# Eight batches of attention on one core: y of batches 0 to 6 as three rounded products, with loads and orders rearranged

## The chip, the cores and the metric

The kernel runs on one NeuronCore of a Trainium2 chip. The metric is the device time of one execution in microseconds (us), here the median of three executions; lower is better.

## The reference, cut to what matters

x has eight batches of 256 positions with 128 channels. Two blocks follow each other, and each adds to its input.

```python
# block 1: group norm (32 groups of 4 channels), full attention over the 256 positions, output product
h = group_norm(x, gn_scale, gn_bias)
q, k, v = conv1x1(h, wq, bq), conv1x1(h, wk, bk), conv1x1(h, wv, bv)
scores = jnp.einsum('bqc,bkc->bqk', q, k) * c ** (-0.5)
attn = jax.nn.softmax(scores, axis=-1)
x1 = conv1x1(jnp.einsum('bqk,bkc->bqc', attn, v), wo, bo) + x
# block 2: linear attention with 8 heads of 16 channels
q, k, v = split(x1 @ w_qkv + b_qkv)
q = softmax(q, over the 16 channels of a head);  k = softmax(k, over the 256 positions)
context = jnp.einsum('nelk,neld->nekd', k, v)
out = jnp.einsum('nekd,nelk->neld', context, q) @ w_out + b_out
return x1 + out * sigmoid(gamma) + beta
```

## The kernel before, in words

Everything is held channels by positions: a batch of x is one tile of 128 partitions (channels) by 256 positions, and no loop is left; each engine runs a list of steps written out by hand, one list per engine, and every step that needs another engine's result waits on a counting semaphore.

*Loads and stores.* SyncE's queue issues x of batches 0 to 7, then `vo_s` (the value and output weights of block 1) and `one_s` (the weights of block 2), and later a store for each batch behind its last sum. ScalarE's queue issues `qk_s`, the vectors with the query and key weights.

*Block 1.* VectorE takes statistics of each channel (`channel_stats`), spreads them (`spread_stats`), TensorE adds them over the groups (`gather`), VectorE aggregates (`group_stats`), GpSimd raises the variance to -1/2 (`set_rstd`) and VectorE writes hT (`h_norm`). STAT_SETS says which batches share a spread and a gather. Query and key weights are one matrix A, so that a batch has the products u = A h (`u_product`) and scores = u h (`s_product`), and value and output weights are one matrix `wvo` (`val_product`). Then come the largest score of a row (`s_max`, VectorE), the exponentials (`s_exp`, ScalarE), reciprocal and normalisation (`s_recip` on VectorE, `normal_probs` on GpSimd), transposes on TensorE (`p_transposes`), their copy (`pT_copy`, ScalarE), `att_product`, and x1 (`x1_sum`, VectorE).

*Block 2.* `v_product`, `q_product` and `kT_product` on TensorE, for two batches at a time where a call has a second argument 2; k's maximum, exponential, transposes and copy (`k_max`, `k_exp_t`, `k_transposes`, `k_copy`); q's bias, transpose in 32 by 32 blocks, maxima, shift, exponential, sums, reciprocal, normalisation and transpose back (`q_bias`, `q_turn`, `q_maxima`, `q_shift`, `q_exp`, `q_sums`, `q_recip`, `q_normal`, `q_turn_back`), which go round ScalarE, VectorE and GpSimd; the context (`ctx_product`, masked to the heads by `ctx_mask`), the small matrix m (`m_product`, scaled by 1 over k's sum in `m_copy`), y (`y_product`) and the last sum (`y_sum`, VectorE) into `y_all`, where `x1_plus_bias` has put x1 and the bias.

*Two kinds of product.* A product of float32 operands is two records in the profile. `split_product` (L980 to L983) writes each operand as a rounded part (hi, type float32r) and the rest (lo), and adds three products of such parts: hi hi, hi lo, lo hi. Batches in PLAIN take u and the scores in full precision, the others as split products, for which ScalarE rounds (`h_high`, `u_high`) and VectorE or GpSimd subtracts (`h_low`, `u_low`). q and k of block 2 are split products of x1T_hi and x1T_lo; values, attention, v, context, m and y are in full precision.

Of the kernel before, what the change touches and what calls it, by code (L numbers as in the profile page):

```python
# [21 lines left out]
def build(nc, xT, w_qk, w_vo, w_one, yT):  # L22
# [8 lines left out]
    PLAIN = [0]  # L31
    STAT_SETS = [(0, 1), (1, 3), (3, 5), (5, 8)]
    EPS_SETS = [0]
    BQ_SET = len(STAT_SETS)

    with ExitStack() as ctx:
# [42 lines left out]
        uT = sb("uT", [P, B, L])  # L79
# [18 lines left out]
        m_s = sb("m_s", [P, B, C])  # L98
        y_all = sb("y_all", [P, B, L])
# [3 lines left out]
        AB_PS = 3  # L103
        WVO_PS = 7
        VB_PS = 0
        YB_PS = 7
        GR_PS = 2
        GATHER_PS = [0, 4, 5, 5]
        U_PS = [6, 4, 6, 7, 5, 1, 1, 4]
        S_PS = [1, 3, 4, 2, 7, 5, 2, 1]  # L110
        VAL_PS = [2, 0, 3, 6, 2, 7, 4, 5]
        ATT_PS = [0, 6, 0, 3, 0, 6, 5, 4]
        KT_PS = [4, 0, 7, 0, 6, 0, 1, 4]
        QT_PS = [6, 0, 1, 0, 4, 0, 3, 5]
        V_PS = [5, 0, 0, 0, 2, 0, 7, 5]
        KTR_PS = [3, 0, 0, 0, 6, 0, 6, 3]
        CTX_PS = [6, 3, 0, 3, 4, 0, 2, 7]
        M_PS = [3, 1, 6, 2, 1, 3, 6, 0]
        Y_PS = [7, 0, 2, 5, 4, 5, 3, 7]
# [38 lines left out]
        eps_ready, half_ready, ident_ready, groups_ready, heads_ready, bq_ready = (sem(n) for n in ("eps_ready", "half_ready", "ident_ready", "groups_ready", "heads_ready", "bq_ready"))  # L158
        sig_plus, a_lo_ready, rstd_ready, h_lo_ready_pool, pn_ready, w1_lo_ready = (sem(n) for n in ("sig_plus", "a_lo_ready", "rstd_ready", "h_lo_ready_pool", "pn_ready", "w1_lo_ready"))
        x1T_lo_ready_pool, qsh_ready_pool, q_ready, x1b_ready_pool, sig_exp, a_ready = (sem(n) for n in ("x1T_lo_ready_pool", "qsh_ready_pool", "q_ready", "x1b_ready_pool", "sig_exp", "a_ready"))  # L160
        a_hi_ready, u_ready, wvo_ready, wvo_plain_ready, h_hi_ready, val_ready_act = (sem(n) for n in ("a_hi_ready", "u_ready", "wvo_ready", "wvo_plain_ready", "h_hi_ready", "val_ready_act"))
        probs_ready, u_hi_ready, pT_ready, x1T_hi_ready_act, qb_ready, kexp_ready = (sem(n) for n in ("probs_ready", "u_hi_ready", "pT_ready", "x1T_hi_ready_act", "qb_ready", "kexp_ready"))
        k_ready, qexp_ready, v_ready, m_ready_act, place_ready, stats_ready = (sem(n) for n in ("k_ready", "qexp_ready", "v_ready", "m_ready_act", "place_ready", "stats_ready"))
        spread_ready, sig_ready, a_scaled_ready, mv_ready, a_bias_ready, h_ready = (sem(n) for n in ("spread_ready", "sig_ready", "a_scaled_ready", "mv_ready", "a_bias_ready", "h_ready"))
        veps_ready, smax_ready, val_ready_dve, h_lo_ready_dve, s_inv_ready, w1_hi_ready = (sem(n) for n in ("veps_ready", "smax_ready", "val_ready_dve", "h_lo_ready_dve", "s_inv_ready", "w1_hi_ready"))
        u_lo_ready, v_bias_ready, x1T_ready, x1T_hi_ready_dve, x1T_lo_ready_dve, kmax_ready = (sem(n) for n in ("u_lo_ready", "v_bias_ready", "x1T_ready", "x1T_hi_ready_dve", "x1T_lo_ready_dve", "kmax_ready"))
        qt_ready, qmax_ready, kinv_ready, qsum_ready, qinv_ready, ctx_ready = (sem(n) for n in ("qt_ready", "qmax_ready", "kinv_ready", "qsum_ready", "qinv_ready", "ctx_ready"))
        qT_ready, m_ready_dve, y_bias0_ready, y_bias_ready, x1b_ready_dve, qsh_ready_dve = (sem(n) for n in ("qT_ready", "m_ready_dve", "y_bias0_ready", "y_bias_ready", "x1b_ready_dve", "qsh_ready_dve"))
        y_ready, eps_done, a_done, gr_done, gather_done, a_bias_done = (sem(n) for n in ("y_ready", "eps_done", "a_done", "gr_done", "gather_done", "a_bias_done"))
        u_done, wvo_done, s_done, val_done, v_bias_done, pT_done = (sem(n) for n in ("u_done", "wvo_done", "s_done", "val_done", "v_bias_done", "pT_done"))  # L170
        att_done, kT_done, qT_done, ktr_done, v_done, ctx_done = (sem(n) for n in ("att_done", "kT_done", "qT_done", "ktr_done", "v_done", "ctx_done"))
        m_done, y_bias_done, y_done = (sem(n) for n in ("m_done", "y_bias_done", "y_done"))
# [4 lines left out]
        @block.sync  # L177
        def _(sp):
            def load_x(b):
                sp.dma_start(xT_all[:, b, :], xT[b]).then_inc(x_in[b], 16)  # L180

            def load_vo():
                sp.dma_start(vo_s[:, :], w_vo).then_inc(vo_in, 16)

            def load_one():
                sp.dma_start(one_s[:, :], w_one).then_inc(one_in, 16)

            def store(b):
# [12 lines left out]
            sp.wait_ge(y_ready, 1)  # L201
            store(3)
            sp.wait_ge(y_ready, 2)
            store(0)
            sp.wait_ge(y_ready, 3)
            store(1)
            sp.wait_ge(y_ready, 4)
            store(2)
            sp.wait_ge(y_ready, 5)
            store(5)  # L210
            sp.wait_ge(y_ready, 6)
            store(4)
            sp.wait_ge(y_ready, 7)
            store(7)
            sp.wait_ge(y_ready, 8)
            store(6)
            sp.wait_ge(stored, 16 * B)

        @block.gpsimd
        def _(pool):  # L220
# [10 lines left out]

            def make_eps():
# [3 lines left out]

            def make_half():
                pool.memset(neg_half[:, :], -0.5).then_inc(half_ready, 1)
# [12 lines left out]
            def make_heads():  # L251
                pool.memset(same_head[:, :], 1.0).then_inc(pool_set, 1)
                squares(same_head, HD, 5, heads_ready)

            def scale_bq():
                pool.wait_ge(spread_set, 1)
                pool.tensor_scalar(spread[:, BQ_SET, 0:1], vec(BQ), SCALE, None, ALU.mult).then_inc(bq_ready, 1)

# [9 lines left out]

            def h_low(b):
# [51 lines left out]
            pool.wait_ge(h_hi_ready, 4)  # L321
            h_low(4)
# [955 lines left out]
```

## Time and profile before

| | before |
|---|---|
| median of 3 runs | 56.83 us (56.73 to 56.84) |
| the profiled execution | 56.7 us, its span 55.0 us |
| granted TensorE clock | 1.00 of full speed |
| TensorE busy | 50.0 us, 91% |
| VectorE busy | 45.8 us, 83% |
| ScalarE busy | 38.9 us, 71% |
| GpSimd busy | 35.3 us, 64% |
| data read and written | 1.58 MB and 1.05 MB |

PE is TensorE, DVE is VectorE, ACT is ScalarE, POOL is GpSimd, SPq is the queue of SyncE. Times count from the start of the span. A step's busy time runs to the end of its last write, and the next step of the same engine may start before that; what a step costs an engine that is full is the distance from its start to the next start.

### The profile page before, as it was taken

Reading aid. Unit: us, or ns where it says so; the run is one execution under the profiler, and the core shown is the slowest. Engines: PE = TensorE matmul, PEld = TensorE weight load, DVE = VectorE, ACT = ScalarE, POOL = GpSimd, SP = SyncE. Lnnn points to the kernel's source line nnn. Section 1 sums busy time; section 2 is a strip of 40 time slices with the busy share of each in tenths; the row PEclk is TensorE's granted clock in tenths of the full one; section 3 lists DMA queues with packets and bytes.
Section 4 is the critical chain, followed back from the end, with each engine's and each line's share of the span. In section 5 each row is a group of like instructions: output and inputs, shape, how many; then the busy total and the mean of one; then the engine's idle time right before and its main releaser. Section 6 shows DMA issues by size and latency. Waiting matters only on the chain.

```text
span 55.0 us, 1049 instructions
## 1 busy us (share of the span) xinstructions
PE 50.0 (91%) x342; PEld 45.9 (84%) x342; DVE 45.8 (83%) x134; ACT 38.9 (71%) x117; POOL 35.3 (64%) x58
## 2 busy tenths in 40 slices
PE   4979488999999999999999999999999999999900
PEld 4959248999999999888988999998989999999500
DVE  2436999999799774899984999999999999999640
ACT  1912208999299999995999859996973959965300
POOL 5784619849927789987049559049979999733000
PEclk9999999999999999999999999999999999999999
DMA  0688960000000000000000000000000141120253
GB/s 0 125 236 283 265 233 7 0 0 0 0 18 0 0 0 6 0 0 0 0 0 0 0 0 12 0 0 0 0 0 0 54 136 61 34 95 0 101 180 107
DMA packets 2741, 2.69 MB, mean 49 GB/s; under 512 B 304, under 2 KB 2608, under 8 KB 2736
## 3 DMA queue, kind: packets, MB, share of 16 engines
q1 hardware_dynamic: 2592, 2.49, 14.7%
q10 hardware_dynamic: 144, 0.14, 0.8%
q8 instruction: 2, 0.03, 0.2%
q14 instruction: 3, 0.02, 0.1%
HBM read 1.58 MB, written 1.05 MB: 48 GB/s over the span
## 4 chain that ended last, share of the span: by engine, by line
PE 79%; DMA 7%; SPq 6%; DVE 2%; issue 1%
PE bank L1040 13%; PE bank L981 8%; PE bank L982 8%; PE bank L983 8%; DMA vo_s<-in_w_vo 7%; PE bank L1063 7%; PE bank L1024 6%; PE bank L1058 6%; PE bank L1034 6%; SPq L180 6%; PE bank L1074 6%; PE bank L1068 3%; PE bank L1053 3%; PE bank L1016 2%; DVE y_all L716 2%; PE bank L1010 1%
## 5 line engine op out<-in xcount | busy, mean ns | idle before, releaser
L274 POOL TENSOR_TENSOR probs<-probs,s_inv 128x512 f32<-128x512 f32 x8 | 8.7, 1090 | 2.9 <-DVE s_inv L649 2.9
L408 ACT ACTIVATE probs<-bank,neg_smax 128x256 f32<-128x256 f32 x16 | 7.5, 485 | 1.2 <-DVE neg_smax L639 1.2
L1040 PE MATMUL bank<-probsT,vals 128*128 128x256 f32 x32 | 8.1, 381 | 0.0
L289 POOL TENSOR_TENSOR q<-q,q_inv 128x512 f32<-128x512 f32 (+1 forms) x5 | 4.4, 886 | 4.0 <-DVE q_inv L690 4.0
L639 DVE TENSOR_REDUCE neg_smax<-bank 128x2 f32<-128x512 f32 x8 | 5.4, 681 | 1.2 <-PE bank L983 1.2
L1040 PEld LDWEIGHTS bank<-probsT,vals 128*128 128x128 f32 x32 | 5.7, 190 | 0.6
L285 POOL TENSOR_TENSOR q<-q,q_max 128x512 f32<-128x512 f32 (+1 forms) x4 | 3.4, 843 | 2.6 <-DVE q_max L681 2.6
L416 ACT ACTIVATE probsT<-bank 128x512 f32<-128x512 f32 x8 | 4.9, 614 | 0.0
L1063 PE MATMUL bank<-k_exp,v 128*128 128x128 f32 x32 | 4.8, 279 | 0.0
L1034 PE MATMUL bank<-ident,probs 128*128 128x128 f32 x32 | 4.8, 272 | 0.0
L663 DVE SCALAR_TENSOR_TENSOR x1T<-bank,v_bias,xT_all 128x256 f32<-128x256 f32 x8 | 3.8, 478 | 1.0 <-PE bank L1040 1.0
L293 POOL TENSOR_TENSOR y_all<-x1T,y_bias 128x256 f32<-128x256 f32 x7 | 4.7, 685 | 0.0
L1074 PE MATMUL bank<-qT,m_s 128*128 128x256 f32 x16 | 4.6, 385 | 0.0
L281 POOL TENSOR_TENSOR x1T_lo<-x1T,x1T_hi 128x256 fp32r<-128x256 f32 x5 | 3.7, 730 | 1.1 <-ACT x1T_hi L419 1.1
L981 PE MATMUL bank<-hT_hi,uT_hi 128*128 128x256 f32 x14 | 4.3, 305 | 0.0
L1063 PEld LDWEIGHTS bank<-k_exp,v 128*128 128x128 f32 x32 | 4.2, 191 | 0.1
L1024 PE MATMUL bank<-wvo,hT 128*128 128x128 f32 x32 | 4.2, 275 | 0.0
L1058 PE MATMUL bank<-one_s,x1T 128*128 128x128 f32 x32 | 4.2, 275 | 0.0
L981 PE MATMUL bank<-x1T_hi,w_hi 128*128 128x512 f32 (+1 forms) x10 | 4.2, 421 | 0.0
L422 ACT ACTIVATE qc<-bank,qk_s 128x512 f32<-128x512 f32 (+1 forms) x5 | 3.1, 614 | 1.6 <-PE bank L983 1.6
L604 DVE BATCH_NORM_STATS2 stats<-xT_all 128x6 f32<-128x256 f32 x8 | 3.2, 402 | 1.2 <-DMA xT_all<-in_x 1.2
L716 DVE SCALAR_TENSOR_TENSOR y_all<-bank,sig,y_all 128x256 f32<-128x256 f32 x8 | 3.8, 480 | 0.5 <-PE bank L1074 0.4
(121 smaller groups left out, 163.6 us busy)
## 6 DMA issues: line engine op xcount, KB each, us to landing
xT_all<-in_x SPq DMA_DIRECT2D x8, 128.0 KB, 3.4
out_y<-y_all SPq DMA_DIRECT2D x8, 128.0 KB, 1.7
one_s<-in_w_one SPq DMA_DIRECT2D x1, 256.0 KB, 4.0
qk_s<-in_w_qk ACTq DMA_DIRECT2D x1, 134.0 KB, 3.0
vo_s<-in_w_vo SPq DMA_DIRECT2D x1, 128.0 KB, 3.8
```

The source lines that it names most:

```text
L274: pool.tensor_tensor(probs[:, b, :, :], probs[:, b, :, :], s_inv[:, b, :].unsqueeze(2).to_broadcast([P, J, L]), ALU.mult).then_inc(pn_read ...
L408: e = act.activation(probs[:, b, j, :], full(S_PS[b])[:, j, :], ACT.Exp, bias=neg_smax[:, b, j:j + 1], accum_out=s_sum[:, b, j:j + 1])
L416: act.activation(probsT[:, b, :, :], full(S_PS[b]), ACT.Copy).then_inc(pT_ready, 1)
L639: dve.tensor_reduce(neg_smax[:, b, :], full(S_PS[b]), AX_X, ALU.max, negate=True).then_inc(smax_ready, 1)
L716: dve.scalar_tensor_tensor(out=y_all[:, b, :], in0=wide(Y_PS[b]), scalar=sig[:, :], in1=y_all[:, b, :], op0=ALU.mult, op1=ALU.add).then_in ...
L981: pe.matmul(out_ps, w_hi, m_hi, start=True, stop=False)
L1024: m = pe.matmul(pairs(VAL_PS[b])[:, j, :], hT[:, b, j * P:(j + 1) * P], wvo[:, :], start=True, stop=True)
L1034: t = pe.transpose(full(S_PS[b])[:, k, j * P:(j + 1) * P], probs[:, b, j, k * P:(k + 1) * P], ident[:, :])
L1040: m = pe.matmul(wide(ATT_PS[b]), vals[:, b, k, :], probsT[:, b, k, :], start=(k == 0), stop=(k == J - 1))
L1058: m = pe.matmul(blocks(V_PS[b], n)[:, i, :], several(x1T, b, n)[:, i * P:(i + 1) * P], w1_v, start=True, stop=True)
L1063: m = pe.matmul(square(CTX_PS[b]), v1[:, b, j * C:(j + 1) * C], k_exp[:, b, j * C:(j + 1) * C], start=(j == 0), stop=(j == J - 1))
L1074: pe.matmul(wide(Y_PS[b]), m_s[:, b, :], qT[:, b, :], start=True, stop=True).then_inc(y_done, 1)
```

## The change

It does the following.

1. Loads: one queue, SyncE's, in the order x of batch 0, `qk_s`, x of batch 1, `vo_s`, x of batches 2 to 7, `one_s`. ScalarE's queue issues nothing.
2. PLAIN is [0, 1] instead of [0]; STAT_SETS is (0), (1), (2, 3), (4 to 7) instead of (0), (1, 2), (3, 4), (5 to 7).
3. y of batches 0 to 6 is a split product of m and of the transposed q. ScalarE rounds both (`m_high`, which takes the place of `m_copy`, and `qT_high`), VectorE subtracts for m (`m_low`), GpSimd for the transposed q (`qT_low`; batch 0 on VectorE). The parts of q are written over x1T_hi and x1T_lo. Batch 7 keeps its full precision.
4. Steps go to other engines: the normalisation of batch 2, the copy of probsT of batch 7, the copy of v of batches 0 and 1, `wvo_copy`, `scale_bq` and three `h_high` to VectorE; `w1_high`, a value copy to ScalarE; the shift of q of batches 4 and 5 to GpSimd.
5. The lists of all engines are in another order, and the products lie in other PSUM banks. The batches go through block 1 in the order 0, 1, 3, 2, 4, 5, 6, 7 or close to it, and the y products come in the order 0, 1, 3, 4, 7, 6, 2, 5.

The core of the diff (bank numbers, names of semaphores and moved definitions left out):

```diff
-    PLAIN = [0]
-    STAT_SETS = [(0, 1), (1, 3), (3, 5), (5, 8)]
+    PLAIN = [0, 1]
+    STAT_SETS = [(0, 1), (1, 2), (2, 4), (4, 8)]
+    Y_SPLIT = [0, 1, 2, 3, 4, 5, 6]
...
             load_x(0)
+            sp.dma_start(qk_s[:, :], w_qk).then_inc(qk_in, 16)
             load_x(1)
+            load_vo()
             load_x(2)
...
-            load_vo()
             load_one()
...
+            def qT_low(b):
+                pool.tensor_tensor(x1T_lo[:, b, :], qT[:, b, :], x1T_hi[:, b, :].bitcast(F32), ALU.subtract).then_inc(qT_lo_ready_pool, 1)
...
+            def qT_high(b):
+                act.activation(x1T_hi[:, b, :], qT[:, b, :], ACT.Copy).then_inc(qT_hi_ready, 1)
+            def m_high(b):
+                act.activation(m_hi[:, b, :], square(M_PS[b]), ACT.Copy, scale=k_inv[:, b:b + 1]).then_inc(m_hi_ready, 1)
...
+            def m_low(b):
+                dve.scalar_tensor_tensor(out=m_lo[:, b, :], in0=square(M_PS[b]), scalar=k_inv[:, b:b + 1],
+                                         in1=m_hi[:, b, :].bitcast(F32), op0=ALU.mult, op1=ALU.subtract).then_inc(m_lo_ready, 1)
...
             def y_product(b):
-                pe.matmul(wide(Y_PS[b]), m_s[:, b, :], qT[:, b, :], start=True, stop=True).then_inc(y_done, 1)
+                if b in Y_SPLIT:
+                    m = split_product(wide(Y_PS[b]), m_hi[:, b, :], m_lo[:, b, :], x1T_hi[:, b, :], x1T_lo[:, b, :])
+                else:
+                    m = pe.matmul(wide(Y_PS[b]), m_s[:, b, :], qT[:, b, :], start=True, stop=True)
+                m.then_inc(y_done, 1)
```

The new order of VectorE from its sums of q of batches 0 and 1 on, waits left out:

```
q_sums(0,2) s_max(6) q_recip(0,2) s_max(7) x1_sum(5) s_recip(6) x1T_high(4) k_max(2,2) q_turn_back(0,2)
s_recip(7) x1T_low(5) q_turn(2,2) k_recip(2,2) k_max(0,2) q_maxima(2,2) x1T_low(4) pT_copy(7) x1_sum(6)
qT_low(0) k_recip(0,2) x1_plus_bias(6) q_sums(2,2) x1_sum(7) q_recip(2,2) q_turn(4,2) k_max(4,2)
q_maxima(4,2) ctx_mask(1) q_turn_back(2,2) ctx_mask(0) k_max(6) q_turn(6) k_recip(4,2) k_max(7)
q_sums(4,2) ctx_mask(2) q_recip(4,2) ctx_mask(3) m_low(0) q_maxima(6) k_recip(7) m_low(1) q_turn(7)
q_turn_back(4,2) q_maxima(7) y_sum(0) ctx_mask(7) y_sum(1) q_sums(6) m_low(3) k_recip(6) q_recip(6)
q_sums(7) ctx_mask(4) q_recip(7) y_sum(3) q_turn_back(6) ctx_mask(6) m_low(4) q_turn_back(7) m_low(2)
ctx_mask(5) m_low(6) y_sum(4) y_sum(7) m_low(5) y_sum(2) y_sum(6) y_sum(5)
```

GpSimd's list ends with `q_shift(7) qT_low(4) qT_low(5) q_normal(6) q_normal(7) qT_low(6)`, ScalarE's with `m_copy(7) m_high(4) qT_high(6) m_high(6) m_high(5)`.

## Rows read from the trace of the kernel before

**Rows 1.** The page's busy times by engine (busy us, share of the span, instructions)

```profile
PE 50.0 (91%) x342; PEld 45.9 (84%) x342; DVE 45.8 (83%) x134; ACT 38.9 (71%) x117; POOL 35.3 (64%) x58
```

**Rows 2.** The chain of waits in order of time: start us, length us, what

```profile
4.54 3.81 DMA vo_s<-in_w_vo
...
33.28 0.12 PE bank L981
...
39.78 0.43 PE bank L1074 x2
...
51.86 0.92 DVE y_all L716 x2
```

**Rows 3.** Busy times by stretch, 35 to 45 us: engines, clock, DMA share, GB/s

```profile
35.00:45.00 10.00, 10.00 (x71) 9.30 (x71) 9.82 (x26) 7.81 (x23) 8.02 (x12) 1.00 0.06 22
```

**Rows 4.** Timeline of the start: start us, length us, engine, line, operation, tiles, count

```profile
0.79 3.71 SPq L180 DMA_DIRECT2D xT_all<-in_x  x8
...
5.19 0.35 DVE L617 SCALAR_TENSOR_TENSOR a_full<-bank,qk_s,a_plain 128x128 f32<-128x128 f32 x1
...
5.46 0.42 DVE L604 BATCH_NORM_STATS2 stats<-xT_all 128x6 f32<-128x256 f32 x1
...
6.37 0.58 POOL L267 TENSOR_TENSOR rstd<-mv,neg_half 128x1 f32<-128x1 f32 x1
...
6.99 0.41 DVE L631 TENSOR_SCALAR hT<-xT_all,mv,rstd 128x256 f32<-128x256 f32 x1
```

**Rows 5.** The transfers by line: engine, operation, count, size, median us from issue to landing

```profile
xT_all<-in_x SPq DMA_DIRECT2D x8, 128.0 KB, 3.4
```

**Rows 6.** Timeline of VectorE, 32 to 34 us: wide steps back to back

```profile
32.22 0.63 DVE L681 TENSOR_REDUCE q_max<-q 128x32 f32<-128x512 f32 x1
32.77 0.68 DVE L674 TENSOR_REDUCE neg_kmax<-bank 128x2 f32<-128x512 f32 x1
33.36 0.28 DVE L693 TENSOR_TENSOR ctxT<-bank,same_head 128x128 f32<-128x128 f32 x1
33.55 0.71 DVE L696 STREAM_TRANSPOSE qT<-q 128x512 f32<-128x512 f32 x1
34.18 0.66 DVE L639 TENSOR_REDUCE neg_smax<-bank 128x2 f32<-128x512 f32 x1
```

**Rows 7.** Timeline of VectorE, 45.6 to 47.4 us: steps of one batch back to back

```profile
45.63 0.45 DVE L678 STREAM_TRANSPOSE q<-qc 128x256 f32<-128x256 f32 x1
46.00 0.39 DVE L674 TENSOR_REDUCE neg_kmax<-bank 128x1 f32<-128x256 f32 x1
46.31 0.40 DVE L681 TENSOR_REDUCE q_max<-q 128x16 f32<-128x256 f32 x1
46.63 0.15 DVE L684 RECIPROCAL k_inv<-k_sum 128x1 f32<-128x1 f32 x1
46.70 0.40 DVE L687 TENSOR_REDUCE q_sum<-q 128x16 f32<-128x256 f32 x1
47.03 0.48 DVE L716 SCALAR_TENSOR_TENSOR y_all<-bank,sig,y_all 128x256 f32<-128x256 f32 x1
47.43 0.24 DVE L690 RECIPROCAL q_inv<-q_sum 128x16 f32<-128x16 f32 x1
```

**Rows 8.** Groups by line and shape: busy us, mean ns of one, idle before

```profile
L281 POOL TENSOR_TENSOR x1T_lo<-x1T,x1T_hi 128x256 fp32r<-128x256 f32 x5 | 3.7, 730 | 1.1 <-ACT x1T_hi L419 1.1
...
L712 DVE TENSOR_TENSOR q<-q,q_max 128x512 f32<-128x512 f32 x1 | 0.7, 723 | 0.0
...
L617 DVE SCALAR_TENSOR_TENSOR a_full<-bank,qk_s,a_plain 128x128 f32<-128x128 f32 x1 | 0.4, 351 | 0.1
```

**Rows 9.** Timeline of GpSimd and VectorE, 23.5 to 26 us

```profile
23.55 1.07 POOL L274 TENSOR_TENSOR probs<-probs,s_inv 128x512 f32<-128x512 f32 x1 [0.30 <-DVE s_inv L649]
...
24.25 0.65 DVE L670 TENSOR_TENSOR x1T_lo<-x1T,x1T_hi 128x256 fp32r<-128x256 f32 x1
...
25.82 0.41 DVE L670 TENSOR_TENSOR x1T_lo<-x1T,x1T_hi 128x256 fp32r<-128x256 f32 x1
```

More of the change, by code:

```diff
@@ L378, in _ @@
             q_normal(7)
+            pool.wait_ge(qT_hi_ready, 7)
+            qT_low(6)
         @block.scalar
@@ L585, in _ @@
+            qT_high(4)
+            act.wait_ge(qsh_ready, 4)
+            q_exp(6)
+            act.wait_ge(qsh_ready, 5)
             q_exp(7)
@@ L692, in ctx_mask, with k_recip, pT_copy, qT_low @@
+            def k_recip(b, n=1):
+                dve.reciprocal(k_inv[:, b:b + n], k_sum[:, b:b + n]).then_inc(kinv_ready, 1)
+            def pT_copy(b):
+                dve.tensor_copy(probsT[:, b, :, :], full(S_PS[b])).then_inc(pT_ready_dve, 1)
+            def qT_low(b):
+                dve.tensor_tensor(x1T_lo[:, b, :], qT[:, b, :], x1T_hi[:, b, :].bitcast(F32), ALU.subtract).then_inc(qT_lo_ready_dve, 1)
             def ctx_mask(b):
                 dve.tensor_tensor(ctxT[:, b, :], square(CTX_PS[b]), same_head[:, :], ALU.mult).then_inc(ctx_ready, 1)
-            def q_turn_back(b, n=1):
-                dve.transpose(several(qT, b, n), several(q, b, n)).then_inc(qT_ready, 1)
@@ L818, in _ @@
+            val_copy(4)
+            dve.wait_ge(h_hi_ready_dve, 2)
+            h_low(5)
+            dve.wait_ge(probs_ready, 4)
+            s_recip(2)
+            dve.wait_ge(u_hi_ready, 3)
+            u_low(4)
+            dve.wait_ge(att_done, 2)
+            x1_sum(1)
+            dve.wait_ge(s_inv_ready, 4)
+            normal_probs(2)
+            dve.wait_ge(u_hi_ready, 4)
+            u_low(5)
+            h_norm(6)
             dve.wait_ge(s_done, 5)
             s_max(4)
-            dve.wait_ge(u_hi_ready, 5)
@@ L835, in _ @@
             s_recip(5)
-            dve.wait_ge(x1T_hi_ready_dve, 1)
-            x1T_low(2)
-            dve.wait_ge(u_hi_ready, 6)
-            u_low(6)
-            dve.wait_ge(kT_done, 1)
-            k_max(0, 2)
-            dve.wait_ge(x1T_hi_ready_act, 3)
-            x1T_low(3)
+            dve.wait_ge(h_ready, 8)
+            h_high(7)
             dve.wait_ge(qb_ready, 1)
             q_turn(0, 2)
+            dve.wait_ge(att_done, 4)
+            x1_sum(2)
+            dve.wait_ge(qt_ready, 1)
@@ L846, in _ @@
+            q_maxima(0, 2)
+            x1_plus_bias(3)
+            dve.wait_ge(u_hi_ready, 5)
+            u_low(6)
+            dve.wait_ge(att_done, 5)
+            x1_sum(4)
+            x1T_high(3)
+            dve.wait_ge(u_hi_ready, 6)
+            u_low(7)
+            dve.wait_ge(qexp_ready, 1)
+            q_sums(0, 2)
             dve.wait_ge(s_done, 7)
             s_max(6)
-            dve.wait_ge(qt_ready, 1)
-            q_maxima(0, 2)
-            dve.wait_ge(att_done, 5)
-            x1_sum(4)
@@ new lines, in _ @@
+            k_recip(2, 2)
+            dve.wait_ge(kT_done, 2)
+            k_max(0, 2)
+            dve.wait_ge(qt_ready, 2)
+            q_maxima(2, 2)
+            x1T_low(4)
+            dve.wait_ge(pT_done, 8)
+            pT_copy(7)
+            dve.wait_ge(att_done, 7)
+            x1_sum(6)
+            dve.wait_ge(qT_hi_ready, 2)
+            qT_low(0)
+            dve.wait_ge(kexp_ready, 2)
+            k_recip(0, 2)
+            dve.wait_ge(x1T_ready, 7)
+            x1_plus_bias(6)
@@ L870, in _ @@
+            dve.wait_ge(qexp_ready, 2)
+            q_sums(2, 2)
+            dve.wait_ge(att_done, 8)
+            x1_sum(7)
+            dve.wait_ge(qsum_ready, 2)
+            q_recip(2, 2)
+            dve.wait_ge(qb_ready, 3)
+            q_turn(4, 2)
+            dve.wait_ge(kT_done, 3)
+            k_max(4, 2)
+            dve.wait_ge(qt_ready, 3)
+            q_maxima(4, 2)
             dve.wait_ge(ctx_done, 1)
             ctx_mask(1)
-            dve.wait_ge(q_ready, 1)
-            q_turn_back(0, 2)
@@ L1007, in u_product, with v_bias_product, val_product @@
                 m.then_inc(u_done, 1)
-            def wvo_product():
-                pe.matmul(square(WVO_PS), wvT, wo, start=True, stop=True).then_inc(wvo_done, 1)
+            def v_bias_product():
+                pe.matmul(square(VB_PS), wvo_plain[:, :], vec_from(GNB), start=True, stop=False)
+                pe.matmul(square(VB_PS), wo, vec_from(BV), start=False, stop=True).then_inc(v_bias_done, 1)
+            def val_product(b):
+                for j in range(J):
+                    m = pe.matmul(pairs(VAL_PS[b])[:, j, :], hT[:, b, j * P:(j + 1) * P], wvo[:, :], start=True, stop=True)
+                m.then_inc(val_done, 1)
             def s_product(b):
@@ L1020, in s_product, with y_bias_product @@
                 m.then_inc(s_done, 1)
[L1022 to L1029 removed]
+            def y_bias_product():
+                pe.matmul(square(YB_PS), wout, vec_from(BV1), start=True, stop=True).then_inc(y_bias_done, 1)
             def p_transposes(b):
@@ L1054, in k_transposes @@
                 t.then_inc(ktr_done, 1)
-            def v_product(b, n=1):
-                for i in range(n * J):
-                    m = pe.matmul(blocks(V_PS[b], n)[:, i, :], several(x1T, b, n)[:, i * P:(i + 1) * P], w1_v, start=True, stop=True)
-                m.then_inc(v_done, 1)
             def ctx_product(b):
```

999 lines of the change are left out of this document (491 added, 508 removed).

## The prediction

> **What bounds the kernel now.** I read the page's busy shares first: TensorE is busy 91% of the span and VectorE 83% [rows 1]. The chain of waits then says which of them sets the end. From 0.8 to 8.35 us it runs through the input queue to the landing of the value weights, and from there it lies on TensorE, matmul behind matmul, until the last two sums on VectorE end at 51.86 + 0.92 = 52.78 us [rows 2]. So TensorE has no gap that matters between 8.4 and 51.9 us. The busy table by stretch shows that VectorE is no spare engine: between 35 and 45 us it is busy 9.82 of 10 us [rows 3]. Its busy time is 45.8 us [rows 1]; less about 1 us of setup before the first statistics, that is 44.8 us between 3.6 and 52.78, a stretch of 49.2, so 4.4 us of idle time is all it has, spread in small waits. The change takes work from the first bound and gives it to the second. My forecast rests on that.
>
> **The start.** Eight loads of x take 3.71 us to issue [rows 4], 0.47 us each, and land 3.4 us (median) after issue [rows 5]. The change puts the first weights second in this queue (they went out on ScalarE's queue beside x of batch 0) and the value weights fourth: issued near 0.8 + 3 x 0.47 = 2.2, landed near 5.6 instead of 8.35. That wait is gone from the path. What is late next is batch 0's normalisation: the scaled matrix at 5.19, the power on GpSimd at 6.37 to 6.95, hT at 6.99 to 7.40, then the first u product [rows 4]. The packed weights may land 0.3 us sooner or later: issued 0.4 later, but no longer sharing the engines. I take 0.1 later. Scaling bq, moved from GpSimd to VectorE, puts a wait for these weights ahead of batch 0's spread, and so ahead of its gather; both are still done by 5.3, when the scaled matrix is. ScalarE's queue loses one issue, for which nothing waits. In the new order VectorE also takes the statistics of batches 2 and 3 ahead of hT of batch 0; those loads are issued fifth and sixth, near 2.7 and 3.1, and land near 6.1 and 6.5 by the median. With 0.4 us for the last statistics and 0.2 for spreading them, hT still starts between 7.0 and 7.3. So the first u product starts near 7.5 us, much as now, bounds 7.3 to 7.8; but TensorE is now full from there on, where before it stood waiting until 8.39.
>
> **TensorE's work.** Two records of a full-precision 256-column product take 0.43 us, one rounded product 0.12 [rows 2]; a 128-column record costs half as much as a 256-column one, 0.11. So y as three rounded products costs 0.35 for 0.43: seven times 0.08 is 0.57 us less. Batch 1 plain costs back 0.08 for u and, with two halves of 0.43 against six products of 0.12, 0.17 for the scores. Net 0.3 us less. From the first u product to the end of the last attention product (batch 7) the new order holds: u 2 x 0.43 + 6 x 0.35 = 3.0; scores 2 x 0.87 + 6 x 0.70 = 5.9; value products 3.5; transposes of the probabilities 3.5; attention 7.0; three paired v products 2.7; three paired q and two paired k products at 0.70, 3.5; two biases and the last gather 0.9. Together 30.0 us. I see one place where it stands: the scores of batch 3 wait for u_low(3), behind ScalarE's exponentials of batch 0, its rounding of w1 (moved there from VectorE) and two copies; 0.3 us, and 0.1 in small ones. So the last attention product ends near 7.5 + 30.0 + 0.4 = 37.9.
>
> **VectorE's work.** Start to start, a 512-wide step costs 0.55 to 0.63 us, a mask 0.19 [rows 6]; a 256-wide q or k step 0.31 to 0.37, a sum 0.40, a reciprocal of k 0.07 [rows 7]. The new steps have no row of their own. m_low reads 128 columns of PSUM and one SBUF tile in a two-operation form; the same form at 128 columns is a_full, 0.35 us long [rows 8], 0.27 to the next start [rows 4]. Ends: 0.19 (a mask) and 0.35; I take 0.27, seven times 1.9. Normalising batch 2 on VectorE is priced by the wide subtraction, 0.72 long [rows 8], 0.64 net. The copies of probsT(7) and v(0,1) are 512 wide, 0.6 each; three h_high 0.2 each; qT_low(0) 0.34; one more bias sum 0.4 to 0.5; wvo's copy and bq together 0.35. Taken away are the wide subtraction (0.64), a u_low (0.4), a value copy (0.34), an x1T_low (0.34), the one m_copy (0.25) and w1's rounding (0.2). Net 2.7 us more on an engine with 4.4 idle. GpSimd gains six qT_low at 0.73 [rows 8], and loses one normalisation; ScalarE gains seven qT_high and rounds m where it copied it. These two have room, but they lengthen the way to a y: the transposed q is rounded, subtracted and only then multiplied.
>
> **Where it ends.** After x1_sum(7) the new order leaves VectorE: eight sums (3.2 with the last one's full length), eight masks (1.6), seven m_low (1.9), six 512-wide steps (3.6), ten 256-wide steps (3.5) and seven reciprocals (0.15 each, their length [rows 7], 1.05), 14.85 us. Nearly every one finds its input ready, since TensorE has only 13.0 us left by then. x1_sum(7) can end at 37.9 + 0.2 + 0.4 = 38.5 by TensorE. By VectorE itself it is later: from q_sums(0,2), which wait on q's round through ScalarE, VectorE, GpSimd and ScalarE until about 29.4, its queue up to x1_sum(7) holds 9.4 us without a gap, 38.8. I take 38.85. The last sum then ends at 53.7 instead of 52.78, 0.92 later. The store behind it is as before. The profiled execution took 56.7 us (span 55.0); the runs' median is 56.83, 0.13 more. 56.7 + 0.92 = 57.6, on the median's footing 57.75: forecast **57.7 us**. By the bounds (start 0.2 sooner or 0.3 later, m_low 0.19 to 0.35, so 0.6 either way, an idle VectorE of 0.3 more) it is 57.0 to 58.4.
>
> **A rule beside a row.** x1T_low on VectorE takes 0.65 us at 24.25 and ends at 24.90, 0.28 behind GpSimd's product of probabilities that ran from 23.55 to 24.62; at 25.82 it takes 0.41 [rows 9]. The Trainium skill (SBUF — State Buffer, Who interferes with whom) says that a VectorE instruction with two SBUF inputs contends with a GpSimd one that reads SBUF, and that the first holds the shared ports for its whole length. By that rule these rows agree, and it speaks against moving subtractions to GpSimd; an estimate by it, five such steps held for half of a GpSimd subtraction each, would add 1.8 us to the sum, where the row's own 0.24 would add 1.1 or less.
>
> **The rivals.**
> - *TensorE stays the bound* (0.2). It needs VectorE's idle time to fall under what the new load leaves: 3.5 + 47.5 of work + idle equals 52.78 at 1.8 us of idle, so that is the point. If it falls to 1.0, the last sum ends at 52.0 and the time is 56.05. For it: TensorE would be done at 7.5 + 42.9 + 0.4 = 50.8, so there is room, and x's statistics no longer interrupt the middle. Against it: waits for attention products and for u_high come on top of each other between 14 and 29 us, some 2.8 us by my count.
> - *A draw* (0.1): idle near 1.8, 56.8 us.
> - *Ports* (0.1): four or five steps with two SBUF operands (x1T_low twice, qT_low, normalised probabilities, a bias sum) meet GpSimd's added subtractions, 0.24 each as in [rows 9], about 1.0 us: 58.7. Against it: steps of that kind are few in the dense stretch, and in the 10 us of [rows 3] both engines were busy over 8 us. The Trainium skill's SBUF — State Buffer, named above, speaks for it.
> - *The rounding chain* (0.1): GpSimd does qT_low(4) and (5), 1.4 us, ahead of q_normal(6) and (7), and the y of batch 6 needs another 0.73 behind a transpose and a rounding. From q_shift(7) on, that chain is 0.6 + 1.4 + 1.2 + 0.5 + 0.4 + 0.7 = 4.8 us. It starts near 46.8 and so ends near 51.6, before VectorE reaches the last sums; if it is 1 us later than I have it, it sets the end, 58.3.
>
> **How the numbers follow.** Forecast 0.5; the two rivals that make it slower still, 0.2 together; the draw 0.1; faster 0.2. A measurement of this kernel can tell 0.2%, 0.11 us, from no change. Slower is 0.7, same 0.1, faster 0.2. The range takes in the bounds above, the draw, the near half of the faster case and the ports' price: 56.4 to 58.7, with some 0.1 left out below and 0.1 above; the likeliest case alone is 57.0 to 58.4.
>
> **What would show it.** Right: first u product near 7.5, wvo's product well before it; VectorE without gaps over 0.1 us from about 30 us to the end; x1_sum(7) ending near 38.9; TensorE with idle stretches after 44 us that masks or m_low release (over 1 us in all); busy VectorE near 48 us. Wrong: a chain of waits that still lies on TensorE to the last us, or VectorE waiting over 0.5 us for products after 40 us; a start under 7.0 or over 8.0; m_low far from 0.35 us long.

## The result and the profile after

The changed kernel takes 58.56 us (median of 4, 58.55 to 58.61) where the kernel before took 56.78 beside it (56.68 to 56.84): ratio 1.032, 95% interval 1.0303 to 1.0336, so 1.8 us slower. The forecast was 57.7 with a range of 56.4 to 58.7. Sign and range held; the loss was 1.78 us where the steps gave 0.92. A few executions of two kernels below fell into a slower state; the medians leave them out.

First the page's busy times, to be held against [rows 1].

```profile
PE 51.5 (91%) x346; PEld 46.7 (82%) x346; DVE 48.4 (85%) x145; ACT 39.7 (70%) x120; POOL 39.2 (69%) x62
```

VectorE is busy 2.6 us longer (forecast 2.7). TensorE's busy time is modelled and hides short idle stretches, so for TensorE I laid the matmuls on their issue times instead (a rounded 256-column record 0.12 us, a full-precision one 0.22, with all gaps between them added up, from the first u product on):

| from the first u product | work | gaps to 10 us | 10 to 20 | 20 to 45 | after 45 | end of TensorE |
|---|---|---|---|---|---|---|
| before | 43.0 | 0.67 | 0.2 | 0.4 | 0.35 | 52.09 |
| after | 42.5 | 0.13 | 1.07 | 0.5 | 2.07 | 53.73 |
| after, y in full precision (e1 below) | 43.0 | 0.13 | 1.08 | 0.4 | 1.01 | 53.16 |

From the first u product on TensorE has 0.54 us less work. Of this, 0.22 is the product for wvo, which now runs ahead of the first u product (at 6.39 below) instead of behind it; the rest, 0.32, is what the split of y saves less what batch 1 costs, and 0.3 was forecast. The start has 0.54 us less waiting. So the product side brought what it should, and TensorE lost it more than twice over: 0.9 us between 10 and 20 us and 1.7 us behind 45 us.

Next the timeline of the changed kernel (start us, length us, engine, line, operation, tiles; in brackets the idle time before and what ended it), one list from all engines.

```profile
6.39 0.39 PE L1057 MATMUL bank<-vo_s 128*128 128x128 f32 x2
...
7.00 0.41 DVE L663 TENSOR_SCALAR hT<-xT_all,mv,rstd 128x256 f32<-128x256 f32 x1 [0.20 <-POOL rstd L264]
...
7.47 0.70 PE L1061 MATMUL bank<-hT,a_full 128*128 128x256 f32 x2
...
14.00 1.02 POOL L264 TENSOR_TENSOR rstd<-mv,neg_half 128x4 f32<-128x4 f32 x1
14.98 1.04 POOL L275 TENSOR_TENSOR probs<-probs,s_inv 128x512 f32<-128x512 f32 x1
...
16.07 0.66 PE L1091 MATMUL bank<-ident,probs 128*128 128x128 f32 x4
...
18.64 0.73 POOL L282 TENSOR_TENSOR x1T_lo<-x1T,x1T_hi 128x256 fp32r<-128x256 f32 x1
...
18.72 0.93 DVE L679 TENSOR_TENSOR hT_lo<-hT,hT_hi 128x256 fp32r<-128x256 f32 x1
...
19.70 0.38 PE L1035 MATMUL bank<-hT_hi,a_hi 128*128 128x256 f32 x1
...
29.90 0.69 DVE L727 TENSOR_REDUCE q_sum<-q 128x32 f32<-128x512 f32 x1
...
38.99 0.48 DVE L701 SCALAR_TENSOR_TENSOR x1T<-bank,v_bias,xT_all 128x256 f32<-128x256 f32 x1
...
49.01 0.39 PE L1035 MATMUL bank<-x1T_hi,m_hi 128*128 128x256 f32 x1 [0.33 <-DVE m_lo L756]
...
50.43 0.25 DVE L753 TENSOR_TENSOR ctxT<-bank,same_head 128x128 f32<-128x128 f32 x1
...
50.73 0.49 PE L1128 MATMUL bank<-one_s,ctxT 128*128 128x128 f32 x2 [0.43 <-DVE ctxT L753]
...
53.26 1.27 DVE L760 SCALAR_TENSOR_TENSOR y_all<-bank,sig,y_all 128x256 f32<-128x256 f32 x3
```

The start is as forecast: hT at 7.00, the first u product at 7.47, wvo's product long done. At 16.07 the transposes of batch 1 start when the probabilities are normalised, which on GpSimd stand behind the last root of the variances. At 19.70 u of batch 5 starts when VectorE has its rest of h: that step takes 0.93 us beside GpSimd's x1T_lo. From 29.90 on VectorE is full but for small gaps; x1 of batch 7 starts at 38.99 and ends at 39.47. Towards the end TensorE waits for VectorE twice, for m_lo of batch 3 and for the masked context of batch 6, and VectorE ends at 53.26 + 1.27 = 54.53 us instead of 52.78.

The chain of waits (start us, length us, what) shows where the path changes engine, to be held against [rows 2].

```profile
38.86 0.44 PE bank L1118 x4
40.00 0.44 PE bank L1105 x4
41.16 0.46 PE bank L1123 x4
41.94 0.62 DVE qT L737
...
46.33 0.59 DVE qT L737
47.23 0.39 DVE y_all L760
47.84 0.48 DVE y_all L760
48.32 0.38 DVE q_sum L727
50.73 0.49 PE bank L1128 x2
```

It lies on TensorE up to 41.6 us, then on VectorE for 9 us, step behind step, to the mask that lets the product at 50.73 start; from there it is on TensorE again until 53.23, and on VectorE for the last sums. (Between 7.47 and 19.7 us it also leaves TensorE twice, for the waits that end at 16.07 and 19.70.) Busy time from 45 to 53 us (in order: stretch, its length, TensorE, weight loads, VectorE, ScalarE, GpSimd, clock, DMA) says the same: VectorE 7.92 of 8 us.

```profile
45.00:53.00 8.00, 7.24 (x56) 6.60 (x55) 7.92 (x29) 5.77 (x19) 6.25 (x10) 1.00 0.15 49
```

### The profile page after: what moved, and what is told of

Its sections match the earlier page's. It is cut to its first block, busy times and chain, and to the rows that moved or that the text cites. A ratio compares the mean times of both kernels' runs of the same rounds, so it can differ in the third digit from the quotient of the medians.

```text
span 56.8 us, 1075 instructions
## 1 busy us (share of the span) xinstructions
PE 51.5 (91%) x346; PEld 46.7 (82%) x346; DVE 48.4 (85%) x145; ACT 39.7 (70%) x120; POOL 39.2 (69%) x62
## 4 chain that ended last, share of the span: by engine, by line
PE 55%; DVE 25%; POOL 9%; ACT 3%; issue 2%; DVEq 1%; POOLq 0%
PE bank L1100 9%; PE bank L1035 7%; PE bank L1037 6%; PE bank L1036 6%; PE bank L1091 6%; PE bank L1105 5%; PE bank L1072 4%; DVE y_all L760 4%; DVE qT L737 3%; POOL rstd L264 3%; DVE ctxT L753 2%; DVE q_sum L727 2%; PE bank L1061 2%; ACT probs L416 2%; POOL probs L275 2%
## 5 line engine op out<-in xcount | busy, mean ns | idle before, releaser
L275 POOL TENSOR_TENSOR probs<-probs,s_inv 128x512 f32<-128x512 f32 x7 | 7.5, 1079 | 2.4 <-DVE s_inv L683 2.4
L282 POOL TENSOR_TENSOR x1T_lo<-x1T,x1T_hi 128x256 fp32r<-128x256 f32 x6 | 4.4, 736 | 1.8 <-ACT x1T_hi L433 1.8
L297 POOL TENSOR_TENSOR x1T_lo<-qT,x1T_hi 128x256 fp32r<-128x256 f32 x6 | 4.4, 733 | 1.5 <-ACT x1T_hi L451 1.4
L430 ACT ACTIVATE probsT<-bank 128x512 f32<-128x512 f32 x7 | 4.3, 607 | 0.8 <-PE bank L1091 0.8
L289 POOL TENSOR_TENSOR q<-q,q_max 128x512 f32<-128x512 f32 (+1 forms) x5 | 4.5, 910 | 0.3 <-DVE q_max L718 0.3
L1072 PEld LDWEIGHTS bank<-wvo,hT 128*128 128x128 f32 x32 | 4.3, 192 | 0.1
L271 POOL TENSOR_TENSOR hT_lo<-hT,hT_hi 128x256 fp32r<-128x256 f32 x4 | 3.0, 754 | 1.8 <-ACT hT_hi L412 1.8
L1091 PEld LDWEIGHTS bank<-ident,probs 128*128 128x128 f32 x32 | 3.6, 140 | 0.8 <-POOL probs L275 0.7
L1105 PEld LDWEIGHTS bank<-one_s,x1T 128*128 128x128 f32 x32 | 4.1, 191 | 0.1
L457 ACT ACTIVATE m_hi<-bank,k_inv 128x128 fp32r<-128x128 f32 x7 | 2.7, 379 | 2.1 <-PE bank L1128 2.1
```

The costliest lines, as they stand in the source:

```text
L282: pool.tensor_tensor(x1T_lo[:, b, :], x1T[:, b, :], x1T_hi[:, b, :].bitcast(F32), ALU.subtract).then_inc(x1T_lo_ready_pool, 1)
L1072: m = pe.matmul(pairs(VAL_PS[b])[:, j, :], hT[:, b, j * P:(j + 1) * P], wvo[:, :], start=True, stop=True)
L1091: t = pe.transpose(full(S_PS[b])[:, k, j * P:(j + 1) * P], probs[:, b, j, k * P:(k + 1) * P], ident[:, :])
L1105: m = pe.matmul(blocks(V_PS[b], n)[:, i, :], several(x1T, b, n)[:, i * P:(i + 1) * P], w1_v, start=True, stop=True)
```

## The experiments

The leading idea (V in the expectations): VectorE, with the new rests of m and the steps moved to it, sets the end. Against it stand the orders (O: single waits in the new lists cost the time, whichever engine is full), SBUF ports (P), GpSimd's longer chain for the rounded q (G), and the loads (L). The excess is that over the median of the kernel before, measured in the same job (56.67 to 56.78 us); the changed kernel has 1.78. The last column is read from the profiled execution: from the first u product to the end of the last sum on VectorE. It leaves out what lies before and behind, and is 45.33 us for the kernel before and 47.05 for the changed one.

| run | median us | ratio (95%) | excess us | u to last sum, us |
|---|---|---|---|---|
| e1 y in full precision | 58.49 | 1.0296 (1.0277 to 1.0315) | 1.74 | 46.73 |
| e2 GpSimd waits for h_low(5) | 58.28 | 1.0268 (1.0253 to 1.0283) | 1.53 | 46.77 |
| e3 without m_low | 57.95 | 1.0210 (1.0194 to 1.0225) | 1.20 | 46.42 |
| e4 without qT_low on GpSimd | 58.70 | 1.0337 (1.0322 to 1.0353) | 1.95 | 46.87 |
| e5 before, with the new loads | 56.89 | 1.0034 (1.0018 to 1.0050) | 0.2 | 45.31 |
| e6 two tail steps earlier | 58.72 | 1.0374 (1.0334 to 1.0413) | 2.02 | 47.14 |
| e7 three steps moved back | 58.97 | 1.0400 (1.0386 to 1.0413) | 2.27 | 47.48 |
| e8 before, with the y split | 62.58 | 1.1086 (1.1028 to 1.1145) | 5.90 | 49.28 |
| e9 one VectorE step more | 59.07 | 1.0433 (1.0416 to 1.0451) | 2.40 | 47.60 |
| e11 both early waits mended | 58.87 | 1.0380 (1.0363 to 1.0397) | 2.20 | 47.38 |
| e12 four transposes more | 58.83 | 1.0419 (1.035 to 1.0489) | 2.16 | 47.35 |
| e13 = e1, four transposes more | 58.95 | 1.0401 (1.0386 to 1.0417) | 2.28 | 47.12 |

One caution: in e1, e4 and e13, the three kernels without GpSimd's six `qT_low`, an execution takes 2.0 to 2.1 us longer than its profiled span, in nearly all others 1.7 to 1.8. So some 0.3 us of their excess lies outside what the profile shows, and why is not shown; against the other kernels these three are better judged by the last column.

**e1: the y split undone alone.** Loads, batch 1 and orders stay new; `m_high` is `m_copy` again, `m_low`, `qT_high`, `qT_low` are gone.

```diff
-    Y_SPLIT = [0, 1, 2, 3, 4, 5, 6]
+    Y_SPLIT = []
```

> The changed kernel with all eight y in full precision again: m_copy in place of m_high, no qT_high, qT_low, m_low; loads, batch 1 and the lists otherwise as changed. Theory V (VectorE's list from 30 us on sets the end): its list is shorter by seven m_low at 0.26 and one qT_low at 0.34, 2.2 us, until TensorE, which gets 0.57 back, is level with it: 56.5 to 57.0 us. Theory O (the new orders and loads cost the time, whatever the y products are): 58 us or more.

V's price was not there: VectorE is busy 1.9 us less (46.5 for 48.4), the excess fell by 0.04 us, and the last sum, counted from the first u product, ends 0.32 us earlier. The timeline of this kernel shows the roles turned round:

```profile
50.45 0.49 PE L1092 MATMUL bank<-one_s,ctxT 128*128 128x128 f32 x2 [0.51 <-DVE ctxT L730]
...
51.41 0.92 DVE L737 SCALAR_TENSOR_TENSOR y_all<-bank,sig,y_all 128x256 f32<-128x256 f32 x2 [0.49 <-PE bank L1098]
52.93 1.27 DVE L737 SCALAR_TENSOR_TENSOR y_all<-bank,sig,y_all 128x256 f32<-128x256 f32 x3 [0.60 <-PE bank L1098]
```

Now VectorE waits for products before its last sums, and TensorE, with 0.57 us more work, still stands 0.67 us for the mask of batch 6. In the new orders the two wait for each other in turn, and the split mostly hands the end from one to the other: it has 0.32 of the 1.72 us by which the last sum ends later than in the kernel before, and 1.40 belong to the rest of the change.

**e9, e12, e13: which engine is the last, asked directly.** One step is added at 44 to 45 us, whose result nobody needs: on VectorE (e9, `spare` is a new tile), on TensorE (e12), and the same on TensorE in e1's kernel (e13).

```diff
             q_recip(4, 2)
+            spare_sums()    # tensor_reduce of q of batches 0 and 1 into spare (e9)
-                for i in range(n * J):                                  # k_transposes (e12, e13)
+                for i in [i for _ in range(2 if b == 4 else 1) for i in range(n * J)]:
```

> The changed kernel with one instruction more on VectorE: a second reduction of the 512-wide queries of batches 0 and 1, behind the reciprocal of batches 4 and 5 at 44.6 us, into a tile that nothing reads. Those before it took 0.67 to 0.68 us and 0.59 to the next start. VectorE bound (theory): its list is dense from there to the last sums, so the end moves by 0.5 to 0.6, 59.1 to 59.2 us. TensorE bound (rival): the 0.49 and 0.60 us for which TensorE stands at 49.0 and 50.7 are waits of single orders and VectorE has room elsewhere: 58.5 to 58.8 us.

> The changed kernel with four instructions more on TensorE: the transposes of the exponentials of batches 4 and 5 at 44.4 us are done twice, 0.43 us more. VectorE bound (theory): TensorE stands for 1.1 us between 48.5 and 50.8 behind VectorE, which swallows it: 58.5 to 58.75 us. TensorE bound (rival): 58.95 to 59.0 us.

> The changed kernel with all y products in full precision (no rounded parts of the masked values or of the queries, as in the run e1 that gave 58.49), and with the transposes of the exponentials of batches 4 and 5 done twice, 0.43 us more of TensorE at 44.3 us. Theory: without the rounded parts it is TensorE that the end hangs on, up to 47.8 us by the chain of that run, so here the same four instructions count in full: 58.85 to 58.95 us. Rival (the orders behind 47.8 us bound both kernels whatever the engines do): 58.4 to 58.6 us.

By the excess, the VectorE step, 0.55 us to the next start, costs 0.62; by the last column it costs 0.55, all of it. The four transposes, 0.43 us, cost the changed kernel 0.38 by the excess and 0.30 by the last column, and e1's kernel 0.54 and 0.39. So V holds in e9, and e13 came out as expected, but e12 did not: TensorE's time in this stretch is not free in the changed kernel either (one of its four runs took 59.69, hence the wide interval). Two timeline rows of e9 (first fence) and two of e12:

```profile
44.59 0.63 DVE L731 TENSOR_REDUCE spare<-q 128x32 f32<-128x512 f32 x1
45.14 0.27 DVE L757 TENSOR_TENSOR ctxT<-bank,same_head 128x128 f32<-128x128 f32 x1
```

```profile
47.68 0.29 DVE L753 TENSOR_TENSOR ctxT<-bank,same_head 128x128 f32<-128x128 f32 x1 [0.18 <-PE bank L1123]
...
49.16 0.38 PE L1035 MATMUL bank<-x1T_hi,m_hi 128*128 128x256 f32 x1 [0.27 <-DVE m_lo L756]
```

In e12 VectorE waits 0.18 us for the later context of batch 7 and TensorE waits for VectorE again 1.5 us on: the two hand the path to each other within a few steps. Whether both engines are at their limit, or one path of waits crosses from one to the other, these steps do not tell apart: either would answer both.

**e3, e4: a part of the split left out.** e3 leaves out `m_low` and its product, e4 `qT_low` of batches 1 to 6 and the product with it (in both y lacks that term for the batches in Y_SPLIT).

```diff
-            m_low(b)        # VectorE, seven (e3)
-            qT_low(b)       # GpSimd, six (e4)
```

> The changed kernel with y of batches 0 to 6 as two products: the rest of m (m_low, on VectorE) and its product are left out, so y is computed less exactly. TensorE loses 7 x 0.12 = 0.8 us, VectorE 7 x 0.26 = 1.8 us of its last 10 us. Theory V: 56.7 to 57.0 us. Rival G (the rounding of q through ScalarE and GpSimd sets the end): that way is untouched, 58.2 to 58.6 us.

> The changed kernel with y of batches 0 to 6 as two products: the rest of q on GpSimd (six qT_low at 0.73, 4.4 us) and its product are left out, so y is computed less exactly. TensorE loses the same 0.8 us as where m_low is left out; VectorE loses nothing. Theory V: 58.1 to 58.6 us. Rival G: 56.7 to 57.5 us.

e4 speaks against G: GpSimd is busy 4.1 us less and TensorE has 0.8 us less work, the median is no lower, and the last sum ends 0.18 us earlier by the last column. e3 gains 0.58 us where VectorE is busy 1.4 us less and TensorE has the same 0.8 us less; neither number was met, for the reason e1 gave. Its timeline shows what comes next:

```profile
49.16 0.71 PE L1112 MATMUL bank<-k_exp,v 128*128 128x128 f32 x4 [0.35 <-ACT v L442]
...
50.73 0.49 PE L1117 MATMUL bank<-one_s,ctxT 128*128 128x128 f32 x2 [0.64 <-DVE ctxT L753]
```

**e6: the two steps for which TensorE waited, moved up in VectorE's list.** With this y of batch 3 on TensorE also waits for `y_sum(1)`.

```diff
-            m_low(3)        # behind q_sums(6)
+            m_low(3)        # ahead of y_sum(1)
-            ctx_mask(6)     # behind q_turn_back(6)
+            ctx_mask(6)     # ahead of y_sum(3)
```

> The changed kernel with two steps moved up in VectorE's list and nothing taken away: m_low(3) from behind q_sums(6) to behind ctx_mask(7), ctx_mask(6) from behind q_turn_back(6) to ahead of y_sum(3). Theory O (the order of the lists costs the time: TensorE stood 0.49 us for m_low(3) and 0.60 for ctx_mask(6)): TensorE gets 0.8 to 1.0 us of that back, time 57.7 to 58.1 us. Theory V (VectorE is full whatever its order): within 0.2 of the changed kernel, 58.4 to 58.7 us.

```profile
50.26 0.49 PE L1129 MATMUL bank<-one_s,ctxT 128*128 128x128 f32 x2 [0.15 <-DVE ctxT L753]
51.23 0.39 PE L1036 MATMUL bank<-x1T_hi,m_hi 128*128 128x256 f32 x1 [0.49 <-DVE m_lo L756]
```

The wait for m_lo of batch 3 is gone and that for the mask of batch 6 is down to 0.15 us, but TensorE stands 0.49 us at 51.23 instead, for the next m_lo, and nothing is gained. That speaks for V in this stretch, where VectorE has no idle time to give, and against O.

**e5: the loads alone, on the kernel before.**

```diff
             load_x(0)
+            sp.dma_start(qk_s[:, :], w_qk).then_inc(qk_in, 16)
             load_x(1)
+            load_vo()
```

> The kernel before with the new order of loads alone (packed weights second in SyncE's queue, value weights fourth), all else as before. The first u product starts near 7.5 us and the value weights are there before it, so TensorE should not stand from 7.9 to 8.39 as before. Theory L (the loads are worth what TensorE stood): 0.4 to 0.5 us less, 56.3 us. Rival (what follows in the old order waits on other engines by the same amount, the loads of x now being later): 56.7 to 56.9 us.

```profile
6.24 0.43 DVE L604 BATCH_NORM_STATS2 stats<-xT_all 128x6 f32<-128x256 f32 x1 [0.19 <-DMA xT_all<-in_x]
...
6.77 0.43 DVE L604 BATCH_NORM_STATS2 stats<-xT_all 128x6 f32<-128x256 f32 x1
...
7.36 0.41 DVE L631 TENSOR_SCALAR hT<-xT_all,mv,rstd 128x256 f32<-128x256 f32 x1
...
9.09 1.13 PE L1016 MATMUL bank<-hT,uT 128*128 128x256 f32 x4 [0.34 <-ACT uT L393]
```

Slower by 0.2 us, not faster by 0.5. The old list has the statistics of batches 2, 3 and 4 ahead of hT of batch 0. x of batch 3 lands later (the wait at 6.24), and hT starts at 7.36 instead of 6.99 [rows 4]; the new list has only batches 2 and 3 there, and hT starts at 7.00. Nor is TensorE's wait gone: it now stands at 9.09 for ScalarE's copy of u, since the old list has no other product to put there, and the last column is that of the kernel before. In this case the earlier value weights gained time only together with the new lists.

**e2, e11: the early waits.** e2 holds GpSimd's x1T_low(0) until VectorE has made h_low(5); e11 does that too, and puts normal_probs(1) ahead of the last root.

```diff
             pool.wait_ge(x1T_hi_ready_act, 1)
+            pool.wait_ge(h_lo_ready_dve, 2)
             x1T_low(0)
...
+            normal_probs(1)   # e11: ahead of set_rstd(3)
             set_rstd(3)
```

> The changed kernel; GpSimd's x1T_low(0) waits until VectorE's h_low(5) is done, so that the two don't run beside each other (h_low(5) took 0.93 us there, 0.41 to 0.42 elsewhere). Theory P (the shared SBUF ports delay h_low(5), TensorE stands for it, and all behind it moves): u(5) starts at 19.2 instead of 19.7 and the time falls by 0.4 to 0.5, to 58.1 us. Rival (a wait there is taken up by waits behind it, since VectorE sets the end): 58.5 us, no change.

> The changed kernel with the two waits mended in which TensorE stood at 14 to 20 us: GpSimd normalises the probabilities of batch 1 ahead of the last root of the variances (now 13.9 instead of 14.98), and starts the rounding rest of x1 of batch 0 only when VectorE has made that of h of batch 5. TensorE stood for 0.9 us there, the terms that the forecast had not. Theory (what is lost there arrives at the end in full, as TensorE and then VectorE have no room to regain it): 57.7 to 57.9 us, the second mend alone having brought 0.28. Rival (the root being later by 1.0 makes h of batches 4 to 7 late, and the stall moves to them): 58.2 to 58.5 us.

In e2 (first fence) the step takes 0.42 us instead of 0.93, u of batch 5 starts at 19.21 instead of 19.70, and 0.25 us reach the end, half of what P expected. In e11 (second fence) the root comes at 15.28 instead of 14.00, hT of the last batches waits for it, x1 of batch 7 slides to 39.30, and the run is 0.4 us slower than the changed kernel: the rival's mechanism was right, and its loss larger than it said (58.87 for 58.2 to 58.5).

```profile
18.73 0.42 DVE L680 TENSOR_TENSOR hT_lo<-hT,hT_hi 128x256 fp32r<-128x256 f32 x1
```

```profile
15.28 1.02 POOL L264 TENSOR_TENSOR rstd<-mv,neg_half 128x4 f32<-128x4 f32 x1
...
16.33 0.73 DVE L664 TENSOR_SCALAR hT<-xT_all,mv,rstd 128x256 f32<-128x256 f32 x2 [0.51 <-POOL rstd L264]
```

**e7: three of the steps that VectorE got, given back.** The copies of probsT(7) and of v(0,1) go to ScalarE, the normalisation of batch 2 to GpSimd.

```diff
-            normal_probs(2)   # VectorE, now GpSimd
-            v_copy(0, 2)      # VectorE, now ScalarE
-            pT_copy(7)        # VectorE, now ScalarE
```

> The changed kernel with three steps given back by VectorE: the copies of probsT(7) and of v(0,1) to ScalarE, the normalisation of batch 2 to GpSimd. VectorE's list is 0.6 us shorter behind 30 us and 1.2 shorter ahead of it. Theory V: the last sum 0.6 us or more earlier, 57.4 to 58.0 us. Theory O: what TensorE waits for in its last 8 us stays in the same place of the lists, 58.4 to 58.8 us.

```profile
37.36 0.48 DVE L707 SCALAR_TENSOR_TENSOR x1T<-bank,v_bias,xT_all 128x256 f32<-128x256 f32 x1 [0.58 <-PE bank L1100]
...
38.36 0.17 DVE L750 RECIPROCAL k_inv<-k_sum 128x2 f32<-128x2 f32 x1 [0.19 <-ACT kT_exp L448]
```

VectorE is freed of three steps (busy 47.1 us for 48.4) and 0.5 us are lost. It waits 0.58 us for the attention product of batch 6 and then for ScalarE, which in e7 is busy for all of 35 to 40 us:

```profile
35.00:40.00 5.00, 5.00 (x31) 4.07 (x29) 4.13 (x12) 5.00 (x15) 2.55 (x4) 1.00 0.01 3
```

So x1 of batch 7 starts at 39.48 instead of 38.99. V fails here: VectorE's load before 39 us is not what alone holds the path. In the changed kernel TensorE and VectorE are busy for 5.00 of these 5 us and ScalarE for 4.90, so what leaves VectorE makes ScalarE late.

**e8: the y split alone, on the orders of before.** The rests stand just behind the steps that they need.

```diff
+    Y_SPLIT = [0, 1, 2, 3, 4, 5, 6]   # STAT_SETS, PLAIN, loads and lists as before
+            qT_low(0); qT_low(1)      # GpSimd, behind normal_probs(7)
+            qT_low(3); qT_low(2)      # GpSimd, behind x1_plus_bias(6)
+            m_low(b)                  # VectorE, seven
```

> The kernel before with the y split alone: batch 0 alone in full precision, its loads and its orders as they were, y of batches 0 to 6 as three products of rounded parts, the seven rounded values and seven rounded queries on ScalarE (the values of batch 0 on VectorE as before), the seven rests of the values on VectorE just behind the places where the values were ready, the seven rests of the queries on GpSimd. Split theory (VectorE is full from 42 us on in the kernel before too, so seven rests at 0.27 each are added to its end): +1.9 us, 58.5 to 58.8 us; more, up to 59.5 us, if GpSimd, busy for 12.6 of the 13.5 us from 36.5 us, with seven times 0.7 us more becomes the last. Orders theory (the new orders cost the 1.7 us that the changed kernel with full-precision y is slower, and the split is free wherever it stands): 56.2 to 56.9 us.

```profile
44.16 0.39 PE L1037 MATMUL bank<-x1T_hi,m_hi 128*128 128x256 f32 x1 [2.23 <-POOL x1T_lo L296]
```

Far slower than either number, 5.9 us. The old list has y of batch 3 on TensorE at 41.7 us; its rest of q comes out of GpSimd's queue 2.5 us later, and all of TensorE's list stands behind it. By the last column 4.0 us are lost up to the last sum. Some 1.5 us more lie behind it: the last store takes 3.4 us from issue to landing where the median is 1.7, and why is not shown. The size is that of my placement; what it shows is that this longer way to y does not fit into a list whose y products follow m at once.

## Why the prediction was right in sign and short in size

- *Start*: u(0) at 7.47 (forecast 7.5), held. The wait of 0.5 us that the earlier value weights were to save is gone in the new lists and not with the old ones (e5).
- *TensorE's work*: 0.32 us less in the products, 0.3 forecast; what failed is the term beside it. "0.3 us, and 0.1 in small ones" of standing before the last attention product was 1.2 us of gaps by 20 us. I had looked for the scores of batch 3 and not for the two places on GpSimd: normal_probs(1) behind a root of 1.02 us, and x1T_low(0) beside h_low(5). They have about 0.5 of the 1.2 us; the rest are smaller gaps.
- *VectorE's work*: 2.6 us more busy time for 2.7. The 2.7 itself is a slip: the parts listed for it add up to 3.3, as the two copies at 0.6 each were counted once, so the agreement is in part luck. The forecast time does not use that sum, but the first rival does. m_low is 0.34 long and takes 0.26 us to the next start (0.35 and 0.27 forecast):

```profile
L756 DVE SCALAR_TENSOR_TENSOR m_lo<-bank,k_inv,m_hi 128x128 fp32r<-128x128 f32 x7 | 2.4, 338 | 0.1
```

- *Where it ends*: the list up to the step behind x1_sum(7) took 9.48 us (9.4), the list behind it 15.15 (14.85). It began 0.5 late, at 29.90 for 29.4. Put as the sum of the first rival, 3.5 + 47.5 + idle = 54.53 gives 3.5 us of idle time, where the forecast had 2.7 and the text "some 2.8 us by my count". That idle time is the mis-sized term, and the step that failed: the forecast had VectorE start its dense list at 29.4 and run it without a gap. It came 0.5 us late to 29.9 and lost 0.3 us in the tail (0.18 of it at 41.47, waiting for a context).
- *The reason given for it* held by half. "The change takes work from the first bound and gives it to the second" describes the trace, and e9 shows that what is added to VectorE there arrives at the end. But e1 shows that the split, which gives VectorE most of its new work, is not what costs most: undone, 0.32 of 1.72 us come back. The other 1.40 us come with the orders, the steps moved, batch 1 and the loads; which of these has how much was not taken apart, and the cause stays open to that extent. The table of gaps only places it: without the split TensorE stands 0.9 us longer than before between 10 and 20 us and 0.7 behind 45, and 0.54 less at the start.
- *The range* held partly by luck. 58.56 lies above the likeliest case alone as it was stated, 57.0 to 58.4, and inside the range only because the ports' price of 1.0 us had been added, which is not what made the difference (e2). The upper bound of the likeliest case was added up wrongly too: 57.75 with 0.3, 0.6 and 0.3 is 58.9, not 58.4.
- *Rivals*: TensorE as the only bound fell (2.07 us of gaps behind 45 us), and with it the draw; the rounding chain fell (e4). The ports were real at one place that cost time, 0.93 us instead of 0.42, and mending it gave 0.25 us (e2), not 1.0; an x1T_low on VectorE beside GpSimd at 34.03 took 0.52 us, the next one 0.41. The rule of the Trainium skill (SBUF — State Buffer, Who interferes with whom), by which a VectorE instruction with two SBUF inputs contends with one of GpSimd that reads SBUF, agrees with these rows; the estimate of 1.8 us worked out from it was too large by far. The steps of the dense tail that read PSUM kept their lengths (m_low 0.31 to 0.35).

No kernel tried here was faster than the one before.

## What to carry to other kernels

Here two engines were nearly full for twenty microseconds, and taking work from one of them gave little (e1, e3) or lost time (e7); before costing such a move, add a dummy step on each engine and see which of them arrives at the end. Count the waits of the early stages on every engine, the quiet one too: of half a microsecond there, half was still missing at the end (e2). A change of orders has to be judged as a whole, since three of four single mends (e6, e7, e11) only moved the wait to another engine.

## What was not expected of the hardware

A subtraction on VectorE of two SBUF tiles took 0.93 us beside two GpSimd steps and 0.42 us with GpSimd idle (e2). The loads of x land 2.6 us after issue (median) in the changed kernel, and 2.3 to 3.1 us in the runs whose weights go through the same queue; with a second queue beside it they took 3.4 us [rows 5], and 3.5 in e8. In e4 the profiled span is 0.2 us shorter than that of the changed kernel and the timed median 0.14 us longer, as said under the table; this stays unexplained.

```profile
xT_all<-in_x SPq DMA_DIRECT2D x8, 128.0 KB, 2.6
```
